# Ternary weight tiles before the additions, the last feed-forward chunk in reverse, and the set-up of the linear attention inside the feed-forward

**Profiler page.** How to read it: one execution, slowest core, us unless ns; L and a number is a source line. 1 busy time by engine, 2 the same in 40 slices (tenths; PEclk the granted TensorE clock), 3 DMA queues, 4 the chain that set the end, 5 groups by cost and what they waited for, 6 DMA issues and landing times.

```text
span 2708.6 us, 33874 instructions; the slowest of 8 cores (2685.5 to 2708.6 us)
## 1 busy us (share of the span) xinstructions
PE 2151.9 (79%) x11650; PEld 1074.6 (40%) x11840; DVE 1136.2 (42%) x1888; ACT 742.1 (27%) x1091; POOL 309.1 (11%) x636
## 2 busy tenths in 40 slices
PE   3997896888888882356757756679999999999996
PEld 2443443333333331233434423344444444444442
DVE  4434854445444565335545445532121212222146
ACT  3554763222222210132131134441111111111122
POOL 4101422000000024311111000010000000000013
PEclk8998997999999996568878977789999999999998
DMA  7545754112112217500000040031111311212014
GB/s 156 100 100 167 245 192 125 55 63 63 55 55 63 70 55 106 73 1 32 9 24 32 16 78 1 1 63 32 32 32 32 63 32 32 46 27 53 32 61 157
DMA packets 98597, 177.92 MB, mean 66 GB/s; under 512 B 31728, under 2 KB 46080, under 8 KB 98432
## 3 DMA queue, kind: packets, MB, share of 16 engines
q0 software_dynamic: 64512, 66.68, 14.4%
q1 hardware_dynamic: 33920, 109.06, 12.4%
HBM read 199.88 MB, written 25.17 MB: 83 GB/s over the span
## 4 chain that ended last, share of the span: by engine, by line
PE 67%; DVE 14%; issue 8%; ACT 4%; POOL 4%; DMA 2%; DVEq 1%; POOLq 0%; ACTq 0%; SPq 0%
PE ps_m L917 15%; PE ps_h L536 8%; PE ps_i5a L899 8%; PE ps_i5b L899 8%; PE ps_qkv L403 6%; PE ps_pj L607 6%; PE ps_y L554 4%; DVE bst L938 4%; DVE wtb L1056 3%; PE ps_om L823 2%; PE ps_o L481 2%; DVE thr L1053 2%; PE ps_w L516 1%; PE ps_s L463 1%; ACT q_fm L1526 1%
## 5 line engine op out<-in xcount | busy, mean ns | idle before, releaser
L1290 DVE SCALAR_TENSOR_TENSOR X<-ps_m,rw_tm,X 128x512 f32<-128x512 f32 x256 | 191.1, 750 | 660.1 <-PE ps_m L917 660.1
L917 PE MATMUL ps_m<-w2b,hm 128*128 128x512 bf16 x2008 | 445.3, 379 | 4.0 <-DVE X L1290 1.9
L917 PEld LDWEIGHTS ps_m<-w2b,hm 128*128 128x128 bf16 x2048 | 200.3, 98 | 244.1 <-issue 3.3
L554 PE MATMUL ps_y<-w2c,hf 128*128 128x512 bf16 x1006 | 231.7, 382 | 20.2 <-DVE X L1082 19.0
L1082 DVE TENSOR_TENSOR X<-X,ps_y 128x512 f32<-128x512 f32 x224 | 148.1, 684 | 223.0 <-PE ps_y L554 223.0
L899 PE MATMUL ps_i5a<-q_fm,w1b 128*128 128x512 bf16 x1003 | 232.6, 382 | 8.9 <-ACT hm L1544 7.6
L899 PE MATMUL ps_i5b<-q_fm,w1b 128*128 128x512 bf16 x1003 | 230.0, 379 | 1.1
L536 PE MATMUL ps_h<-q_fm,w1c 128*128 128x512 bf16 x994 | 226.3, 384 | 1.7 <-issue 0.2
L1544 ACT ACTIVATE hm<-ps_i5a 128x1024 bf16<-128x1024 f32 x64 | 65.5, 1023 | 537.7 <-PE ps_i5a L899 537.7
L607 PE MATMUL ps_pj<-wqkv,n1b 128*128 128x384 bf16 x1024 | 195.7, 345 | 4.9 <-DVE acc L1106 4.9
L403 PE MATMUL ps_qkv<-n_fm,wbuf 128*128 128x512 bf16 x747 | 177.7, 391 | 11.7 <-DVE n_fm L955 6.7
(11 more groups left out here) (303 smaller groups left out, 2328.9 us busy)
## 6 DMA issues: line engine op xcount, KB each, us to landing
wabs<-L_ffn_W SPq DMA_DIRECT2D x64, 512.0 KB, 5.9
tw<-L_ffn_W SPq DMA_DIRECT2D x64, 512.0 KB, 3.7
w1b<-L_ffn_w POOLq DMA_DIRECT2D x8, 2048.0 KB, 13.8
w2b<-L_ffn_w POOLq DMA_DIRECT2D x8, 2048.0 KB, 13.3
xs<-L_attn_x SPq DMA_DIRECT2D x8, 1024.0 KB, 8.4
xin<-L_attn_x POOLq DMA_DIRECT2D x16, 512.0 KB, 8.4
x_sc<-xin POOLq DMA_DIRECT2D x16, 512.0 KB, 5.9
xr<-x_sc SPq DMA_DIRECT2D x16, 512.0 KB, 3.3
```

Of the source, the lines that this page charges most:

```text
L554: ins = t.matmul(ps_y[k % 3][:], hf[n % 2][:, ic * 512 + u * 128:ic * 512 + (u + 1) * 128], w2c[c % 2][:, ic * 1024 + half * 512:ic * 1024 ...
L917: ins = t.matmul(ps_m5[k % 4][:], hm[n % 2][:, ic * 512 + u * 128:ic * 512 + (u + 1) * 128], w2b[:, o + ic * 1024 + half * 512:o + ic * 10 ...
L1290: v.scalar_tensor_tensor(dd, ps_m5[k % 4][:], rw2_tm[:, i * 8 + e:i * 8 + e + 1], dd, ALU.mult, ALU.add).then_inc(s_mev, 1)
```

**Old kernel.**

| what | value |
|---|---|
| time, median of 3 runs | 2712.03 us (2707.67 to 2716.97) |
| profiled execution | 2710.48 us, its slowest core's span 2708.6 us |
| spans of the eight cores | 2685.5 to 2708.6 us, mean granted clock 0.912 to 0.917 |
| PE busy | 2151.9 us, 79% of the span |
| DVE busy | 1136.2 us, 42% |
| ACT busy | 742.1 us, 27% |
| POOL busy | 309.1 us, 11% |
| chain that ended last, by engine | PE 67%, DVE 14%, issue 8%, ACT 4%, POOL 4%, DMA 2% |
| addition of half a row tile into X2 (L1082) | 684 ns each |
| `bn_stats` of half a row tile (L938) | 681 ns each |
| ternary tile, 560 to 985 us: threshold (L1053), then L1056 | 748 ns and 1285 ns |
| x2 of a row tile (L1065) | 1.28 us |
| eviction of a transposed tile (L1404) | 1024 ns |

**Computes.**

```python
def _L0_ffn_ref(x, W1, b1, W2, b2):
    def _ternary(w):
        scale = jnp.maximum(jnp.mean(jnp.abs(w)), 1e-08)
        w_t = jnp.clip(jnp.round(w / scale), -1.0, 1.0)
        return w + jax.lax.stop_gradient(w_t - w)
    h = jnp.einsum('bsd,fd->bsf', x, _ternary(W1)) + b1
    h = jax.nn.gelu(h, approximate=False)
    out = jnp.einsum('bsf,df->bsd', h, _ternary(W2)) + b2
    return out

def _L1_attn_ref(x, basis, q_coeffs, k_coeffs, v_coeffs, o_coeffs, decay_logit, out_scale):
    q_w = (basis @ q_coeffs.T).astype(dtype)
    ...
    queries = jnp.einsum('btv,vc->btc', x, q_w)
    ...
    scores = jnp.einsum('btc,bsc->bts', queries, keys)
    ...
    scores = scores * decay_weights.astype(dtype)[None]
    retrieved = jnp.einsum('bts,bsc->btc', scores, values)
    out = jnp.einsum('btc,vc->btv', retrieved, o_w) * out_scale.astype(dtype)
    return out

# L0_attn: causal softmax attention; L1_ffn: mixture-of-attention, then a
# mixture-of-experts feed-forward, both gated
x = L0_attn_x                                    # 8 x 2048 x 1024
x = x + _layernorm(_L0_attn_ref(_layernorm(x, axis=-1), ...), axis=-1)
x = x + _layernorm(_L0_ffn_ref(_layernorm(x, axis=-1), ...), axis=-1)
x = x + _layernorm(_L1_attn_ref(_layernorm(x, axis=-1), ...), axis=-1)
x = x + _layernorm(_L1_ffn_ref(_layernorm(x, axis=-1), ...), axis=-1)
```

**Change tried.** The two ternary tiles of step n are made ahead of the eight additions of step n and no longer between them. Their transposes move from `ffn_outer` to the two last column blocks of the next `ffn_inner`, and their evictions stand between the gelus. The last chunk takes its groups in the order 3, 2, 1, 0 (`ffn_group`, `y_order`), so that the row tiles that the linear attention takes first are finished first; in its last step VectorE takes the linear attention's statistics of row tiles 15 to 12, and the statistics and x2 of the last four row tiles come after the additions. The fence goes. The ten set-up products of the linear attention stand in the inner steps 29 to 31, with a PSUM tile that shares its bank with that of the weight transposes; their results lie elsewhere in SBUF. GpSimd issues 15 of the 24 `wqkv` loads once step 27 is done, ahead of its work on the rows' 1/std, and the other 9 inside the first part of the linear attention.

```diff
@@ -178,24 +178,24 @@
     v_tm = at("v_tm", [128, NT * 128], BF16, WQ + 8192)
-    Hf = at("Hf", [128, 512], F32, WQ + 12288)
-    Amat = at("Amat", [128, 512], BF16, WQ + 14336)
-    Hb1 = at("Hb1", [128, 512], BF16, WQ + 15360)
+    Hf = at("Hf", [128, 512], F32, ABS0 + 6144)
+    Amat = at("Amat", [128, 512], BF16, ABS0 + 4096)
+    BTm = at("BTm", [128, 512], BF16, ABS0 + 5120)
+    Hb1 = at("Hb1", [128, 512], BF16, ABS0 + 5120)
     n1b = [at("n1b%d" % k, [128, 8 * 512], BF16, REG3 + 8192 * k) for k in range(2)]
-    Zb = at("Zb", [128, 2 * 1024], BF16, REG3 + 16384)
+    Zb = at("Zb", [128, 2 * 1024], BF16, ABS0)
     n3t = [at("n3t%d" % k, [128, D], BF16, REG3 + 20480 + 2048 * k) for k in range(2)]
...
     cf_b = at("cf_b", [128, 4 * 2 * 256], BF16, WS + 8192)
-    basisT = at("basisT", [128, 2 * 1024], BF16, WS + 12288)
+    basisT = at("basisT", [128, 2 * 1024], BF16, WS + 20480)
     qd = [at("qd%d" % k, [128, 256], BF16, WS + 8192 + 512 * k) for k in range(4)]
...
     qk_tm = [at("qk_tm%d" % k, [128, 256], BF16, WS + 15360 + 512 * k) for k in range(2)]
-    BTm = at("BTm", [128, 512], BF16, REG3 + 31744)
     p_tm = [at("p_tm%d" % k, [128, 256], BF16, WS + 16384 + 512 * k) for k in range(4)]
...
@@ -229,7 +229,10 @@
         ps_y = [ps(z, "ps_y%d" % k, [128, 512], F32) for k in range(3)]
-        ps_w = ps(z, "ps_w", [128, 1024], BF16)
+        with ExitStack() as y:
+            ps_w = ps(y, "ps_w", [128, 1024], BF16)
+        with ExitStack() as y:
+            ps_wf = ps(y, "ps_wf", [128, 512], F32)
     with ExitStack() as z:
...
@@ -334,6 +336,12 @@
+    y_order = [i for g_ in (3, 2, 1, 0) for i in range(4 * g_, 4 * g_ + 4)]
+    def ffn_group(n):
+        return n % 4 if n < 28 else 31 - n
...
@@ -522,9 +525,33 @@
+        def l1_setup(k):
+            if k == 0:
+                t.wait_ge(s_bl, 80)
+                t.wait_ge(s_wev, 64)
+            else:
+                t.wait_ge(s_sue, k)
+            if k < 2:
+                for c in range(ND):
+                    ins = t.transpose(ps_w[:, c * 128:(c + 1) * 128], basis_b[:, c * 256 + k * 128:c * 256 + (k + 1) * 128],
+                                      idbf[:])
+            elif k < 6:
+                lt, rt = (cf_b[:, 0:512], cf_b[:, 512:1024]) if k < 4 else (cf_b[:, 1536:2048], cf_b[:, 1024:1536])
+                for hk in range(2):
+                    ins = t.matmul(ps_wf[:, 0:256], lt[:, hk * 256 + (k % 2) * 128:hk * 256 + (k % 2 + 1) * 128],
+                                   rt[:, hk * 256:(hk + 1) * 256], start=(hk == 0), stop=(hk == 1))
+            else:
+                c, half = (k - 6) // 2, k % 2
+                for b in range(2):
+                    ins = t.matmul(ps_wf[:], BTm[:, b * 256 + c * 128:b * 256 + (c + 1) * 128],
+                                   basisT[:, b * 1024 + half * 512:b * 1024 + (half + 1) * 512],
+                                   start=(b == 0), stop=(b == 1))
+            ins.then_inc(s_su, 1)
         def ffn_inner(n):
-            c, g_ = n // 4, n % 4
-            if g_ == 0:
+            c, g_ = n // 4, ffn_group(n)
+            if n % 4 == 0:
                 t.wait_ge(s_wev, 8 * c + 4)
...
@@ -537,10 +564,14 @@
                 ins.then_inc(s_h, 1)
+                if ic >= 2 and 1 <= n <= 28:
+                    wt_transposes(8 + 2 * (n - 1) + ic - 2)
+                if n >= 29 and 4 * (n - 29) + ic < 10:
+                    l1_setup(4 * (n - 29) + ic)
         def ffn_outer(n):
-            c, g_ = n // 4, n % 4
-            if g_ == 0:
+            c = n // 4
+            if n % 4 == 0:
                 t.wait_ge(s_wev, 8 * c + 8)
...
@@ -555,52 +586,24 @@
                     ins.then_inc(s_y, 1)
-                if u % 2 == 1 and n < 28:
-                    wt_transposes(8 + 2 * n + u // 2)
...
         ffn_outer(31)
-        fence(t, 1)
-        t.wait_ge(s_bl, 80)
-        for b in range(2):
-            for c in range(ND):
-                ins = t.transpose(ps_t[b][:, c * 128:(c + 1) * 128],
-                                  basis_b[:, c * 256 + b * 128:c * 256 + (b + 1) * 128], idbf[:])
-        ins.then_inc(s_su, 1)
-        for k in range(4):
-            lt, rt = (cf_b[:, 0:512], cf_b[:, 512:1024]) if k < 2 else (cf_b[:, 1536:2048], cf_b[:, 1024:1536])
-            ch2 = k % 2
-            dst = ps_pr if k < 2 else ps_q1
-            if k > 0:
-                t.wait_ge(s_sue, 2 + k)
-            for hk in range(2):
-                ins = t.matmul(dst, lt[:, hk * 256 + ch2 * 128:hk * 256 + (ch2 + 1) * 128],
-                               rt[:, hk * 256:(hk + 1) * 256], start=(hk == 0), stop=(hk == 1))
-            ins.then_inc(s_su, 1)
-        t.wait_ge(s_sue, 6)
-        for c in range(2):
-            if c == 1:
-                t.wait_ge(s_sue, 7)
-            for half in range(2):
-                for b in range(2):
-                    ins = t.matmul(ps_lo[:, half * 512:(half + 1) * 512], BTm[:, b * 256 + c * 128:b * 256 + (c + 1) * 128],
-                                   basisT[:, b * 1024 + half * 512:b * 1024 + (half + 1) * 512],
-                                   start=(b == 0), stop=(b == 1))
-            ins.then_inc(s_su, 1)
+        t.wait_ge(s_hev, 128)
+        t.wait_ge(s_sue, 10)
...
             if k == 0:
-                t.wait_ge(s_wq[0], 192)
-            if k == 4:
-                t.wait_ge(s_wq[1], 192)
+                t.wait_ge(s_wq[0], 240)
+            if k == 5:
+                t.wait_ge(s_wq[1], 144)
             if k >= 2:
...
@@ -639,6 +642,8 @@
             t.wait_ge(s_e3, p + 1)
+            if p == 0:
+                t.wait_ge(s_yadd, 256)
             if p % 4 > 0:
...
@@ -1059,18 +1063,41 @@
-        def x2_make(i):
-            v.wait_ge(s_yr, i + 1)
-            v.wait_ge(s_xr[i % 2], 16 * (i // 2 + 1))
-            v.scalar_tensor_tensor(xrow(i), xrow(i), rY[:, i:i + 1], xr[i % 2][:],
+        def y_stats(x):
+            i = y_order[x]
+            if x >= 2:
+                v.wait_ge(s_x2y, x - 1)
+            half_stats(xrow(i), x % 2)
+            v.bn_aggr(mvY[:, 2 * i:2 * i + 2], bst[:, 12 * (x % 2):12 * (x % 2) + 12]).then_inc(s_yvar, 1)
+        def x2_make(x):
+            i = y_order[x]
+            v.wait_ge(s_yr, x + 1)
+            v.wait_ge(s_xr[x % 2], 16 * (x // 2 + 1))
+            v.scalar_tensor_tensor(xrow(i), xrow(i), rY[:, i:i + 1], xr[x % 2][:],
                                    ALU.mult, ALU.add).then_inc(s_x2y, 1)
+        def n3_stats(p):
+            half_stats(xrow(15 - p), p % 4)
+            v.bn_aggr(mvA[:, 2 * p:2 * p + 2], bst[:, 12 * (p % 4):12 * (p % 4) + 12]).then_inc(s_m3, 1)
+        def n3_evict(p):
+            v.wait_ge(s_t3, p + 1)
+            if p >= 2:
+                v.wait_ge(s_p, p - 1)
+            v.tensor_copy(n3t[p % 2][:], ps_t[p % 2][:]).then_inc(s_e3, 1)
...
         for n in range(32):
-            c, g_ = n // 4, n % 4
+            c, g_ = n // 4, ffn_group(n)
+            if n < 28:
+                ternary(8 + 2 * n)
+                ternary(9 + 2 * n)
+            if n == 31:
+                x2_make(11)
+                v.wait_ge(s_x2y, 4)
             for u in range(4):
                 i = g_ * 4 + u
-                o = i % 2
                 for half in range(2):
...
@@ -1078,20 +1105,27 @@
                     else:
-                        v.wait_ge(s_yadd, k - 31)
+                        v.wait_ge(s_yadd, 8 * (4 * c - 4 + g_) + 2 * u + half + 1)
                         v.tensor_add(dd, dd, ps_y[k % 3][:]).then_inc(s_yadd, 1)
-                if u % 2 == 0 and n < 28:
-                    ternary(8 + 2 * n + u // 2)
-                if c == 7:
+                x = 4 * (n - 28) + u
+                if 28 <= n < 31:
                     v.wait_ge(s_yadd, 8 * n + 2 * u + 2)
-                    if i >= 2:
-                        v.wait_ge(s_x2y, i - 1)
-                    half_stats(xrow(i), o)
-                    v.bn_aggr(mvY[:, 2 * i:2 * i + 2], bst[:, 12 * o:12 * o + 12]).then_inc(s_yvar, 1)
-                    if i > 0:
-                        x2_make(i - 1)
+                    y_stats(x)
+                    if x > 0:
+                        x2_make(x - 1)
+                elif n == 31:
+                    n3_stats(u)
+        v.wait_ge(s_yadd, 256)
+        y_stats(12)
+        y_stats(13)
+        n3_evict(0)
+        n3_evict(1)
+        x2_make(12)
+        x2_make(13)
+        y_stats(14)
+        y_stats(15)
+        x2_make(14)
         x2_make(15)
-        fence(v, 1)
...
@@ -1167,12 +1195,13 @@
                 break
-            for u in range(4):
-                p = p0 + u
-                half_stats(xrow(15 - p), u)
-                v.bn_aggr(mvA[:, 2 * p:2 * p + 2], bst[:, 12 * u:12 * u + 12]).then_inc(s_m3, 1)
-            n3_evict(p0)
-            n3_evict(p0 + 1)
+            if s4 == 1:
+                v.wait_ge(s_x2y, 16)
+            if s4 > 0:
+                for u in range(4):
+                    n3_stats(p0 + u)
```

(90 more changed lines are left out.)

**After the run.** New time over old: 0.9542, so faster.

The changed kernel takes 2588.15 us (median, 2586.66 to 2589.51 us) against 2714.5 us for the kernel before in the same comparison: a ratio of 0.9542, 95% interval 0.9521 to 0.9564. The medians lie 126 us apart, the ratio gives 124 us, and 124 is used from here on: some executions run slower at a lower granted clock, whatever the kernel, and ratios leave them out (here one of the four of the kernel before, 2742.43 us, without which its median is 2712.03 us).

The account below looks back on a forecast made before the run. TensorE was taken to set the feed-forward's pace, stopping for ternary tiles, with VectorE, then GpSimd's load issues, holding the turn to the linear attention. Saving 82 + 45 = 127 us gave 2585 us, range 2562 to 2612.

Parts of the forecast that it names:

- The waits for ternary tiles go: In the feed-forward, all 56 ternary tiles stop waiting, 1.54 us each: 86 us, taken as 82 us.
- small gaps: In the feed-forward, steps keep a few small gaps, so 82 us is taken in place of 86 us.
- A denser TensorE keeps its clock: In the feed-forward, TensorE need not lose its clock: the late matmuls are 99.5% busy at a granted 1.00.
- The turn to the linear attention is held by the loads: From the first addition of step 28 to the first p product: 125.3 us become 68 us, saving 57 us.
- The estimate of 68 us for the new way: Step 28 to first p product: row tiles 50 us, x2, additions and statistics about 13, last statistics and evictions 5.
- the 12 row tiles at 4.2 us of VectorE: From step 28 on, VectorE is the bound at about 4.2 us a row tile: 50 us for 12.
- Part of it is given back: After the turn, VectorE's left-over 8 us delay the next tiles and loads share queues with old x: 12 us back.
- The strongest way to be slower: Early loads delay 16 old x loads by 9 us each (144 us), transposes' waits half kept (41 us): 2770 us; slower 0.02.

Follow-up runs that it names:

- the two main edits alone: Kernel before with both ternary tiles of a step made ahead of its additions and 15 of 24 loads issued once step 27 is done: ratio 0.9579.

**Why the prediction was right.**

The kernel became 124 us faster by the ratio (0.9542), 2588.15 us; the forecast was 127 us faster and 2585 us. Two causes carry it, and each was measured by itself. VectorE made the ternary weight tiles between its additions, so TensorE stopped before the transposes of each tile: with the tiles made ahead of the additions and nothing else changed, the kernel took 2618.93 us, 95 us less. GpSimd issued 24 weight loads ahead of the 1/std from which the linear attention starts: with 15 of them moved ahead of the last chunk's work and nothing else changed, the ratio was 0.9896, 28 us less. Together 123 of 124 us. That the sum came within 3 us is partly luck: two errors of size stood against each other, 95 us in place of 82, and by the traces 38 us (34 in the mean of the cores) in place of 45.

1. *The waits for ternary tiles go (forecast 82 us, measured 95 us).* The mechanism was right: all but one of the waits went, and TensorE, busy for 83% of the time in these steps, became busy for 429.4 of 430 us. The size was too small twice. A wait was counted as the idle time that the list of waits shows, 1.54 us; but a stop also breaks the overlap of one matmul with the next, and from the start of the 16 matmuls to the start of the transposes the traces show 5.22 and 5.13 us with the stop and 3.46 us without, 1.7 us a tile, 95 us for 56. And 4 us were taken off for small gaps that did not come.

The Trainium skill, "TensorE: Matmul & The Clock Gate", Part 2, says that the drain of one matmul overlaps the fill of the next, so that a stream is cheaper than its single matmuls. The trace agrees in kind: the transposes start 0.16 us before the last matmul's end where nothing stops them, though that end is modelled and only the starts are recorded.

2. *A denser TensorE keeps its clock.* Right for the feed-forward: the granted clock was 1.00 from 450 to 880 us at that density, as it was from 2050 to 2200 us in the mixture-of-experts part of the kernel before. Near the end the changed kernel does lose clock: behind a wait of 3.6 us it was granted 0.51 from 2497 to 2502 us, where the kernel before kept 1.00 behind the same wait, and that costs 4 us on all eight cores.

3. *The turn to the linear attention is held by the loads (forecast: the first p product, the first matmul of the linear attention proper, 57 us earlier counted from step 28, the first of the last chunk; measured 47, in the mean of the cores 43).* The mechanism was right. With all 24 loads put behind the row statistics in the changed kernel, the time rose by 28 us and TensorE waited 36.7 us for GpSimd. The estimate of 68 us for the new way was 11 us short (78.8 us measured), and the mis-sized term is the 12 row tiles at 4.2 us of VectorE, 50 us: they took 59.6 us (880.8 to 940.4). VectorE's timeline of the changed kernel shows both reasons:

```profile
899.82 1.28 DVE L1077 SCALAR_TENSOR_TENSOR X<-X,rsY,xr 128x1024 f32<-128x1024 f32 x1 [4.41 <-DMA xr<-x_sc]
...
910.06 1.28 DVE L1077 SCALAR_TENSOR_TENSOR X<-X,rsY,xr 128x1024 f32<-128x1024 f32 x1 [1.43 <-DMA xr<-x_sc]
...
918.48 1.28 DVE L1077 SCALAR_TENSOR_TENSOR X<-X,rsY,xr 128x1024 f32<-128x1024 f32 x1
923.22 0.69 DVE L1109 TENSOR_TENSOR X<-X,ps_y 128x512 f32<-128x512 f32 x1 [3.46 <-PE ps_y L585]
```

The old x came late twice, 5.8 us together, during the 15 loads or soon after (3.7 to 7.3 us on the eight cores). And at a boundary of steps VectorE sat idle for 3.5 us: TensorE could start the last matmuls of the outer step only at 912.1 us, when VectorE had freed their PSUM tile, then had the next inner step of 8.3 us to do, and began the following outer step at 922.0. A rate per tile, taken from the middle of a step, leaves such boundaries out; the kernel before showed them, with 72 us for 16 tiles (972.65 to 1044.6), 4.5 us each.

4. *Part of it is given back (forecast 12 us).* Right in kind. The eviction of the third normalised tile waited for x2 and statistics of the last row tiles, and the way from first p product to first projection grew from 95.0 to 104.3 us, 9.3 us. Net the turn gained 221.0 - 183.1 = 38 us on the slowest cores, 216.5 - 182.5 = 34 us in the mean of the eight, where 45 were forecast.

5. *The strongest way to be slower (each load of old x late by 9 us, and the waits for the tiles half kept).* It did not come: two late loads of the 16 held VectorE, for 5.8 us, and one wait for a tile was left. The Trainium skill, "DMA: Bandwidth & Descriptors", "Issuing engines are not separate DMA queues", says that transfers issued by different engines run on the same DMA engines and interleave; the trace agrees, with the old x landing in 3.9 us (median) against 3.3 us before, a delay and not a blockade.

What the rest of the change is worth is small. Set-up in the last chunk, reversed order, missing fence and early statistics together bring the first projection 11 us nearer in the traces (182.5 us from step 28, against 193.3 us with the two main edits alone, means of eight cores), of which the fence is 5 us. About 4 of them are lost again to the clock near the end. In the times nothing of it stands clear of noise: with the fence put back the ratio was 0.9530, not above the changed kernel's 0.9542, and the interval with the two edits alone (0.9536 to 0.9622) overlaps too.

The means of the eight cores close the account of the traces: 94 us gained from the first outer product to step 28, 34 us from there to the first projection, 2.5 us lost because the first outer product starts later (465.7 against 463.2 us), 4 us lost to the clock near the end; that makes 122 us, and the mean span fell from 2699.4 to 2577.6 us, by 122 us.

**What to carry to other kernels.**

An instruction that another engine needs soon goes ahead of a row of additions that are paced by that engine, not between them: the same work in another order gave 95 us here. Before a fence or a serial set-up is taken out, look whether it lies beside something longer; here the set-up lay beside 41 us of load issues on GpSimd, which also had four small instructions on the critical path, and moving the loads gave 28 us while putting the fence back cost nothing that the times show. Take a rate per tile over whole steps with their boundaries: 4.2 us from the middle of a step was 4.5 us over 16 tiles. And price a stop of TensorE by the distance between starts in a stretch with it and one without, and not by the listed idle time alone.

**What was not expected of the hardware.**

GpSimd issues 15 of the 256 KB loads of q, k and v weights, each about 1040 small packets (15,600 in all), at 0.87 us each, and then stalls: 19.6 us in the kernel before, 23.1 us with all loads late in the changed kernel, both times exactly behind the 15th. Where 9 loads followed 15 that had long landed, none stalled. That the stall hangs on the small packets still under way is the likely reading, and was not tested by itself; that GpSimd does nothing else during it is shown.

TensorE's clock answered differently to the same wait. Behind 3.6 us of idle near the end it was granted half speed in the changed kernel and full speed in the kernel before; the 16 matmuls behind the wait took 6.23 us and 3.61 us on the two slowest cores, and the stretch that holds them was 4 us longer on all eight. What made the difference was not tested.
